# One-hot matrices by destination: kept in DRAM from layer 0 on and loaded in layers 1 to 3

**Trace summary.** One profiled execution on the slowest core, in us unless ns is written; L12 is line 12 of the kernel. 1 busy time (PEld: TensorE's weight loads), 2 busy tenths in 40 slices (PEclk: granted clock), 3 DMA queues, 4 the chain that ended last, 5 costly groups with the idle time before them and its releaser, 6 DMA issues. The chain is left out here.

```text
span 8243.8 us, 223867 instructions
## 1 busy us (share of the span) xinstructions
PE 5014.5 (61%) x26302; PEld 4022.0 (49%) x26302; DVE 4543.0 (55%) x26676; ACT 4855.7 (59%) x34797; POOL 6008.7 (73%) x6357
## 2 busy tenths in 40 slices
PE   6888888888443443443433443344358888888888
PEld 5777677767333333333333333333346566565565
DVE  5555555556555555655544444444466666666565
ACT  5666666665555555555555555555556666666665
POOL 6777777775677777777677777777757777777775
PEclk9999999999999999999999999999999999998998
DMA  3222222221333333333211111111124444444443
GB/s 85 55 56 55 55 55 56 55 55 46 84 83 85 84 82 85 85 82 85 68 41 42 41 41 41 42 41 41 42 77 122 119 119 119 116 121 117 117 117 99
DMA packets 540945, 621.30 MB, mean 75 GB/s; under 512 B 249848, under 2 KB 425721, under 8 KB 539257
## 3 DMA queue, kind: packets, MB, share of 16 engines
q0 software_dynamic: 199680, 307.11, 16.9%
q1 hardware_dynamic: 339665, 296.85, 12.4%
q10 hardware_dynamic: 112, 4.92, 0.3%
HBM read 583.67 MB, written 24.58 MB: 74 GB/s over the span
## 5 line engine op out<-in xcount | busy, mean ns | idle before, releaser
L854 ACT ACTIVATE cols<-nodes_b 96x1 f32 x16640 | 1994.6, 194 | 1015.6 <-issue 962.7
L854 ACT ACTIVATE cols<-nodes_a 96x1 f32 x16640 | 1991.3, 194 | 965.2 <-issue 959.2
L605 PE MATMUL ps<-hot,msg 128*96 128x64 f32 x9984 | 1616.3, 331 | 1105.7 <-DVE nodes_b L1039 531.3
L605 PEld LDWEIGHTS ps<-hot,msg 128*96 128x96 f32 x9984 | 1497.2, 240 | 1517.9 <-issue 845.7
L532 POOL DMA_INDIRECT gat<-tab_a,idx x1560 | 1478.2, 948 | 561.2 <-issue 448.7
L532 POOL DMA_INDIRECT gat<-tab_h,idx x1560 | 1518.6, 973 | 485.6 <-issue 474.2
L532 POOL DMA_INDIRECT gat<-in_x,idx x1560 | 1473.3, 944 | 499.6 <-issue 463.0
L532 POOL DMA_INDIRECT gat<-tab_x,idx x1560 | 1473.7, 945 | 498.6 <-issue 473.6
L1014 DVE COPY cols<-nodes_b 96x1 f32 x9984 | 1203.3, 150 | 1055.0 <-issue 1054.2
L1014 DVE COPY cols<-nodes_a 96x1 f32 x9984 | 1202.2, 150 | 774.5 <-issue 774.0
L605 PE MATMUL ps<-hot,gat 128*96 128x64 f32 x3328 | 633.1, 372 | 1104.9 <-DMA gat<-tab_x,idx 690.5
(11 more groups left out here) (128 smaller groups left out, 3866.0 us busy)
## 6 DMA issues: line engine op xcount, KB each, us to landing
attr<-in_attr SPq DMA_DIRECT2D x832, 192.0 KB
drow<-in_dst_rows SPq DMA_DIRECT2D x832, 64.0 KB
attr<-in_attr0T SPq DMA_DIRECT2D x416, 64.0 KB
gat<-in_x,idx POOLq DMA_INDIRECT x1560
gat<-tab_h,idx POOLq DMA_INDIRECT x1560
gat<-tab_x,idx POOLq DMA_INDIRECT x1560
gat<-tab_a,idx POOLq DMA_INDIRECT x1560
bwin<-tab_b SPq DMA_DIRECT2D x832, 24.0 KB
```

What stands on the lines that cost most here:

```text
L605: mm = pe.matmul(ps[b][0:D, 0:WIN], lhs[:, j * D:(j + 1) * D], hot[:, g.slot(4), j * WIN:(j + 1) * WIN], start=(j == 0), stop=(j == J - 1))
L854: ins = act.activation(cols[0:D, column(place):column(place) + 1], XT[l][:, bass.ds(node, 1)], ACT.Identity)
```

**Starting point.**

| what | before |
|---|---|
| median of 3 runs | 8237.96 us (8235.3 to 8243.45) |
| profiled execution | 8245.59 us, span 8243.8 us |
| PE busy | 5014.5 us (61%) |
| DVE (VectorE) busy | 4543.0 us (55%) |
| ACT (ScalarE) busy | 4855.7 us (59%) |
| POOL (GpSimd) busy | 6008.7 us (73%) |
| DMA queue q1 (hardware) | 296.85 MB, 12.4% of 16 engines' span |
| DMA queue q0 (software: gathers) | 307.11 MB, 16.9% |
| mean DMA rate | 75 GB/s |

**Task.**

```python
# layer 0
msg = relu(x[src] + edge_attr @ We + be)
aggr = segment_sum(msg, dst)
# layer 1
msg = gelu(x @ W_pre + b_pre)[src] * bases
aggr = segment_sum(msg, dst)
# layer 2
pooled = segment_sum(x[src], dst)
# layer 3
e = concatenate([h[src], h[dst]], axis=-1)
e = relu(e @ Wm1 + bm1) @ Wm2 + bm2
m = segment_sum(e * drop_mask, dst)
# every layer: an MLP on the nodes, a residual, layernorm
```

**Modification.** VectorE builds the one-hot matrix in layer 0 alone. SyncE stores each one (128 KB) to a DRAM tensor there, and in layers 1 to 3 loads it into the same four slots, four groups after the slot's last use. TensorE waits for that load instead of for VectorE. In layer 0 VectorE waits for a slot's store before it writes the slot again. The copy of the numbers 0 to 63 to PSUM at the end of layer 2 is gone.

```diff
--- before.py
+++ after.py
@@ -19,6 +19,7 @@
 STEP = dict(norm=3, back=3, new_x=3, table=4, rows=5)
 SLOTS = 8
 ROWSLOTS = 4
+HOTSLOTS = 4
 EPS = 1e-5
 STAGES = 6
 PRIME = 2
@@ -151,6 +152,9 @@
         tab_b3 = nc.dram_tensor("tab_b3", (NP, D), F32, kind="Internal").ap()
         bounds_dram = nc.dram_tensor("bounds_dram", (2, G), F32, kind="Internal").ap()
 
+
+
+        hot_dram = nc.dram_tensor("hot_dram", (G * P, J * WIN), F32, kind="Internal").ap()
 
         nodes_a = sb("nodes_a", [D, NP + WIN])
         nodes_b = sb("nodes_b", [D, NP + WIN])
@@ -163,7 +167,7 @@
         bwin = sb("bwin", [2 * WIN, ROWSLOTS, D])
         raw = sb("raw", [P, 2, J * D])
         msg = sb("msg", [P, 2, J * D])
-        hot = sb("hot", [P, 4, J * WIN])
+        hot = sb("hot", [P, HOTSLOTS, J * WIN])
         hotT = sb("hotT", [2 * WIN, 2, GE // 2])
         hid = sb("hid", [D + 1, 2, GE])
         rel = sb("rel", [P, G * J])
@@ -257,6 +261,8 @@
         raw_ready = sem("raw_ready")
         msg_ready = sem("msg_ready")
         hot_ready = sem("hot_ready")
+        hot_stored = [sem(f"hot_stored{q}") for q in range(HOTSLOTS)]
+        hot_loaded = [sem(f"hot_loaded{q}") for q in range(HOTSLOTS)]
         hotT_ready = sem("hotT_ready")
         pre_ready = sem("pre_ready")
         hid_ready = sem("hid_ready")
@@ -388,6 +394,17 @@
                     sp.dma_start(src_list[:, QUAD * rows.start:QUAD * rows.stop].rearrange("a (p j) -> a p j", j=J),
                                  a["src_cols"][rows, bass.ds(group, J)].unsqueeze(0)).then_inc(list_loaded[h], 16)
 
+            def store_hot(g):
+                q = g.slot(HOTSLOTS)
+                sp.wait_ge(hot_ready, g.value(1, 1))
+                sp.dma_start(hot_dram[bass.ds(g.value(P), P), :], hot[:, q, :]).then_inc(hot_stored[q], 16)
+
+            def load_hot(l, g):
+
+                q = g.slot(HOTSLOTS)
+                sp.wait_ge(seg_done, g.value(1, l * G - HOTSLOTS + 1))
+                sp.dma_start(hot[:, q, :], hot_dram[bass.ds(g.value(P), P), :]).then_inc(hot_loaded[q], 16)
+
             def load_attributes(l, g, early=False):
                 q = g.slot(SLOTS)
                 if not early:
@@ -469,6 +486,14 @@
                         g_attr, g_rows = g.back(2 if l == 3 else 0), g.back(ROWSLOTS)
                         if l != 2 and g_attr.within(G) and not early:
                             load_attributes(l, g_attr)
+                        g_hot = g.back([7, 4, 4, 5][l])
+                        if l and g_hot.i is None and g_hot.const == 0:
+                            for q in range(HOTSLOTS):
+                                sp.wait_ge(hot_stored[q], 16 * (G // HOTSLOTS + 1))
+                        if l == 0 and g_hot.within(G):
+                            store_hot(g_hot)
+                        if l and g_hot.within(G):
+                            load_hot(l, g_hot)
                         if l == 3 and g_rows.i is None and g_rows.const == 0:
 
                             sp.wait_ge(stored[0], stored_all(2, 0))
@@ -595,7 +620,11 @@
             def window_sums(l, g, lhs):
 
                 b = g.slot(2)
-                pe.wait_ge(hot_ready, g.value(1, l * G + 1))
+                if l == 0:
+                    pe.wait_ge(hot_ready, g.value(1, 1))
+                else:
+                    pe.wait_ge(hot_loaded[g.slot(HOTSLOTS)],
+                               g.uses(HOTSLOTS).value(16, 16 * ((l - 1) * (G // HOTSLOTS) + 1)))
 
                 pe.wait_ge(window_added, g.value(1, l * G + SLOTS - 1))
                 if l == 3:
@@ -603,7 +632,7 @@
                     pe.matmul(ps[b][0:D, WIN:CB], ident[:, 0:D], iota[:, WIN:CB], start=True, stop=True)
                 for j in range(J):
                     mm = pe.matmul(ps[b][0:D, 0:WIN], lhs[:, j * D:(j + 1) * D],
-                                   hot[:, g.slot(4), j * WIN:(j + 1) * WIN], start=(j == 0), stop=(j == J - 1))
+                                   hot[:, g.slot(HOTSLOTS), j * WIN:(j + 1) * WIN], start=(j == 0), stop=(j == J - 1))
                 mm.then_inc(seg_done, 1)
 
             def edge_product(lhs, bank, weights):
@@ -987,6 +1016,8 @@
                                (n_ready, PRIME), (r_ready, PRIME), (tx_ready, PRIME), (xc_ready, PRIME),
                                (tab_ready, PRIME), (cols_used, 1), (act_copied, 2), (dve_copied, 2)]:
                 dve.sem_inc(primed, by)
+            for q in range(HOTSLOTS):
+                dve.sem_inc(hot_stored[q], 16)
             dve.sem_inc(prep_done, 1)
             general = is_general(dve)
             dve.wait_ge(x_loaded, 16)
@@ -1016,9 +1047,9 @@
                 if position % SLOTS == SLOTS - 1:
                     ins.then_inc(dve_copied, 1)
 
-            def build_hot(l, g):
-
-                dve.tensor_tensor(hot[:, g.slot(4), :].rearrange("p (j w) -> p j w", j=J),
+            def build_hot(g):
+                dve.wait_ge(hot_stored[g.slot(HOTSLOTS)], g.uses(HOTSLOTS).value(16, 16))
+                dve.tensor_tensor(hot[:, g.slot(HOTSLOTS), :].rearrange("p (j w) -> p j w", j=J),
                                   ps[NUMBERS][:, 0:WIN].unsqueeze(1).to_broadcast([P, J, WIN]),
                                   rel[:, bass.ds(g.value(J), J)].unsqueeze(2).to_broadcast([P, J, WIN]),
                                   ALU.is_equal).then_inc(hot_ready, 1)
@@ -1160,7 +1191,8 @@
                     for s, c, stage in laps(dve, NCH, LAP, lag):
                         if s.within(G):
                             q, b = s.slot(SLOTS), s.slot(2)
-                            build_hot(l, s)
+                            if l == 0:
+                                build_hot(s)
                             to = gat_slot(s, l)
                             if l < 2 and copied(s, l):
                                 dve.wait_ge(rows_made, lap_value(s, l))
@@ -1231,8 +1263,6 @@
                     dve.wait_ge(xc_ready, (l + 1) * NCH + PRIME)
                     dve.wait_ge(r_ready, (l + 1) * NCH + PRIME)
                     link(dve.memset(AGG[3][:, :], 0.0))
-                    dve.wait_ge(tab_ready, 2 * NCH + PRIME)
-                    link(dve.tensor_copy(ps[NUMBERS][:, 0:WIN], iota[:, 0:WIN]))
                 elif l < 2:
 
                     dve.wait_ge(xc_ready, (l + 1) * NCH + PRIME)
```

**Estimate beforehand.** It took GpSimd's gathers to pace layers 0 to 2 and SyncE layer 3: 68 to 169 us more over 26 laps, taken as 130 us, almost nothing elsewhere, giving 8365 us, range 8190 to 8440.

**After the run.** New time over old: 1.0369, so slower.

The changed kernel took 8544.44 us (median of 4 runs, 8541.64 to 8545.77) against 8237.27 us before on the same chip: a ratio of 1.0369, with a 95% interval of 1.0356 to 1.0382, so 307 us slower. The prediction said slower, 8365 us, and at most 8440.

What follows compares the result with a forecast made beforehand.

Steps and rivals of the forecast that it cites:

- layers 1 and 2 would neither gain nor lose: Layers 1 and 2: GpSimd's gathers set the pace, so taking away VectorE's one-hot building is worth nearly nothing.
- a lighter VectorE could win back at most 112 us in layer 3: Layer 3: gather gaps that are not issue, 112.5 us, are all that a lighter VectorE could recover.
- the rival of the prediction, 8150 us: Layer 3: VectorE delays it, new load fills SyncE's hidden waiting, most of 112 us returns; about 8150 us; chance of faster 0.18.
- SyncE would bound layer 3: Layer 3: SyncE is nearly full and would need 81 to 85 us a lap after the change.
- 9.3 was forecast: SyncE in layer 3: one added load per group, 16 x 0.58 = 9.3 us a lap.
- The upper end, 85 us: SyncE in layer 3: upper end of the 81 to 85 us a lap needed after the change.
- 75.6 us of work before the change: SyncE in layer 3: about 75.6 of the 78.4 us lap is its own work.
- SyncE then needs 81 to 85 us a lap against 78.4: SyncE in layer 3: 2.6 to 6.5 us more a lap, times 26 laps, 68 to 169 us slower.
- the 2.8 that the prediction took: SyncE in layer 3: its wait for TensorE, 70.6 us in 25 laps, 2.8 us a lap.

**Why the prediction was right on the side and wrong on the size.**

**Main cause.** The loss is SyncE's instruction stream in layer 3, which already held back the end of every lap (a lap is 16 groups of 512 edges). To each lap the change added one DMA issue per group (a plain group went from 3.96 to 4.47 us on SyncE), a standstill at the jump back of SyncE's loop (from 0.7 to 3.2 us between the issues on either side of it) and a wait for a matrix slot to come free. With one other DMA per group taken from SyncE, and its loop short enough and placed so that the jump took 0.7 us again, the complete change with all its loads took 8284.79 us, 1.0062 times the kernel before, in place of 1.0369. SyncE then had somewhat less to issue than before the change (a plain group in 3.68 us), so the issue and the standstill are at most five sixths of the loss.

**That layers 1 and 2 would neither gain nor lose: right.** The gathers' gaps in layer 2 were 498.6 us before and 498.7 after, and 485.6 us both times in layer 1. GpSimd's rate of gathers sets the pace there, and VectorE's freed time has nobody waiting for it.

**That a lighter VectorE could win back at most 112 us in layer 3: a bound, and the measured gain is nought.** A kernel that neither built nor loaded the matrices in layer 3, with SyncE's loop moved so that the jump took 0.7 us as before, took 8234.91 us, a ratio of 1.0003 (0.9994 to 1.0013). Part of the freed time became waiting: VectorE's wait for the window's rows, which SyncE loads, rose from 22.3 to 69.3 us. The tail of each lap was at SyncE's pace already: before the change VectorE used the rows of the 13th and 14th group 1.8 us after their issue. So the rival of the prediction, 8150 us, had no ground: GpSimd's 112 us of gaps were not VectorE's doing.

**That SyncE would bound layer 3: right, and the total of its work fell inside the forecast.** The prediction put SyncE at 81 to 85 us a lap after the change. Measured: a lap of 90.1 us, of which SyncE waited 7.6, leaves 82.5 us of its own. The parts were other ones, though: 16 x (4.47 - 3.96) = 8.2 us of issue where 9.3 was forecast, and 2.5 us or more at the jump that nobody had counted. The upper end, 85 us, stood on 75.6 us of work before the change, where 70.4 were measured. So that the total fits is in part luck: a start that was too high made up for the standstill that was left out.

**The step that failed: "SyncE then needs 81 to 85 us a lap against 78.4".** This set SyncE's work against the old lap, as if all of its waiting could be filled with work. By that rule 82.5 us of work would have cost (82.5 - 78.4) x 26 = 107 us; layer 3 lost 302. Waits of SyncE's queue in layer 3 from 6200 to 8100 us, before the change:

```profile
SPq L400 <- DVE nodes_a L1039: 128.0, 51, 6.6
SPq L377 <- PE pre L693: 67.0, 24, 3.8
```

and after it:

```profile
SPq L406 <- PE ps L634: 121.1, 44, 5.1
SPq L417 <- DVE nodes_a L1070: 39.1, 20, 2.1
```

Before, SyncE waited 195 us in 24.2 laps of 78.4 us, 8.0 us a lap and not the 2.8 that the prediction took (it had left out the first of these rows). After, 160 us in 21.1 laps, 7.6 us a lap. Its work grew by 12 us a lap and its waits, in sum, stayed, so nearly the whole of the added work went into the lap: 12 x 26 = 312 us, against 302 measured in layer 3.

The waits stayed in sum only. The same rows of the kernel that neither builds nor loads in layer 3, with its standstill (8338.83 us), and then of that kernel with one small load per group that waits for no slot (8452.48 us):

```profile
SPq L417 <- DVE nodes_a L1070: 136.7, 41, 8.0
SPq L383 <- PE pre L722: 67.7, 23, 3.6
```

```profile
SPq L384 <- PE pre L727: 53.4, 20, 3.1
SPq L422 <- DVE nodes_a L1075: 50.6, 20, 7.0
```

The waits fell from 8.9 to 4.8 us a lap (of 82.8 and 87.0 us): the issue of the small load added 8.3 us of work, and half of that was filled in. The complete change does no more work on SyncE than this kernel (82.5 us a lap against 82.2), but it has the new wait for a matrix slot, 121.1 of the 160 us, and so 7.6 us of waiting. That wait stands ahead of the second group of a lap and uses up SyncE's lead there: 3.0 us in place of 8.4.

**The standstill at the jump.** With neither building nor loading in layer 3, SyncE's instructions there are those of before, and the kernel was still 112 us slower (8338.83 us): the trace shows 2.79 us at the jump back in a lap, in which SyncE waits for nothing that the profile shows. Moving that loop by 110 instructions that are never executed brought it to 8234.91 us. By itself a standstill of 2.8 us in 25 laps is 70 us; the rest of the 104 us went with it, and how is not shown. In the built programs, counted from their start, the loop runs from instruction 16 to 365 of a pair of blocks of 256 before the change and where it was moved (the jump takes 0.7 us), and from 162 to 511 where it stands still. In the changed kernel the loop has 404 instructions and lies over three blocks. The Trainium skill, "Runtime: NRT & Kernel Launch", section "Instruction fetch mechanics", says that instructions come in blocks of 256, of which an engine holds two, and that a taken branch to a target outside these stalls for a fetch. The standstill in the changed kernel agrees, and so would the loop from 162 to 511 if the program lies an instruction further on in its blocks on the chip than this count has it, which no run shows. But the same loop of 404 instructions, moved to run from 16 to 420 and so within two blocks, stood still as well (3.0 to 4.0 us from the store to the next load). That a fetch of code is the reason is therefore argued, not shown; that the place of the loop decides is shown.

**What the parts are worth.** They were measured one on top of the other and need not add in another order: the standstill 104 us (8234.91 to 8338.83), the issue of one small load per group 114 us more (to 8452.48), and the full load into one of four slots some 86 us more by the ratios (1.0265 to 1.0369). As SyncE's own work did not grow in that last step, and its waits grew by 2.8 us a lap, 73 us in 26 laps, nearly all of it is the wait for a slot. Eight slots in place of four won back only some 43 us (1.0316), because a second standstill of 2.09 us came with them at the jump. Against the bytes as a large cost stands that with ScalarE issuing the same loads the kernel took 8339.29 us, and that VectorE there waited only 31.6 us for window rows.

One thing was not separated. TensorE's granted clock, averaged from 6200 to 8100 us, was 0.91 of 2.4 GHz before the change and 0.85 after (a mean over its two levels, 1.2 and 2.4 GHz), where TensorE was busy for 77% of that stretch in place of 82%; with one DMA per group less on SyncE it was 0.89. How much of the loss passes through the slower clock no run tells.

**What to carry to other kernels.**

An engine that only issues DMAs is a worker with a full day too: count its time per group, about half a microsecond for each DMA here, before handing it work from a compute engine, and look where in a loop its waits stand, since a wait in one place pays only in part for lateness in another: of 8.3 us of added work a lap, half was filled in here. When a kernel gets slower after work was taken out of it, look at the jumps of its loops: code that only moved cost 104 us here, and a second standstill hid a part of what eight slots were worth. And work that shows as busy time on an engine is worth nothing to remove where the engine would then wait for another, as VectorE did for SyncE's rows.

**What was not expected of the hardware.**

The place of a loop in its engine's program changed the time by 1.3%: 8338.83 against 8234.91 us, with the same instructions executed.

ScalarE as the issuer had a price too: with one load per group on ScalarE in layer 3, and SyncE's loop moved so that its jump took 0.7 us, the kernel took 8334.47 us, where 8234.91 us were measured without any loads. TensorE's waits for ScalarE's `hid` rose from 99.3 to 241.4 us from 6200 to 8100 us.

In the profiles of three of the kernels TensorE's granted clock lay at half, 1.2 GHz, through the whole of layers 1 and 2. The clock's row of the page of the kernel that neither builds nor loads in layer 3, in 40 slices of the span, and its gathers in layer 1:

```profile
PEclk9999999999555555555555555555589888888888
...
L557 POOL DMA_INDIRECT gat<-tab_h,idx x1560 | 1496.5, 959 | 484.1 <-issue 466.1
```

In the changed kernel the same slices stand at 9, 2.4 GHz, and layer 1's gathers took 1498.3 us with 485.6 of gaps. TensorE was busy three to four tenths of these slices in both, just after layer 0 with eight tenths. Half the clock cost nothing there, because GpSimd sets the pace.
